# Two graph layers on one core: first picks masked through the spare half of their buffer, a new order of the work, and two of eight feature chunks scaled by VectorE

## The chip, the cores and the metric

The kernel runs on one core of one Trainium2 chip. The metric is the device time of one execution in microseconds (us). Of the kernel before, three timed runs gave 1172.84, 1173.34 and 1176.71 us, so their median is 1173.34 us.

The engines are called by the short names of the profile: PE is TensorE (matrix products), DVE is VectorE, ACT is ScalarE, POOL is GpSimd, and SP is SyncE, which here only issues DMAs.

## The reference

The input is x (4096 nodes by 256 numbers) and adj, a symmetric 4096 x 4096 table of booleans. Layer 0 takes, for each node, the first 16 neighbours by index (where a row has fewer than 16, `top_k` fills up with the lowest indices that are no neighbours), averages their features, and runs a two-layer perceptron; layer 1 is attention masked by adj:

```python
_, idx = jax.lax.top_k(fake_edge_mask.astype(jnp.float32), 16)
res = jnp.sum(x[idx], axis=1) / 16
out0 = jax.nn.relu((x + res) @ W1 + b1) @ W2 + b2          # 256 -> 512 -> 256
...
scores = jnp.where(adj.T, q @ k.T, -1e30)                  # q, k, v = states @ W.T
attn = jnp.where(adj.T, jax.nn.softmax(scores, axis=1), 0.0)
out1 = attn @ v
...
h = jnp.maximum(_layernorm(x), 0.0);  x = x + out0(h)
h = jnp.maximum(_layernorm(x), 0.0);  x = x + out1(h)
```

## The kernel before

**Blocks.** The 4096 nodes are cut into 8 blocks of 512. For each block b the first layer needs the picks: a 4096 x 512 table of bytes that says which nodes are among the first 16 neighbours of each node of the block. It stands in one half of `picked` (`picked[:, b % 2]`), in 8 column chunks of 4 tiles of 128 x 512; a chunk is loaded from adj (`load_cols`) and then ANDed with a mask of "still among the first 16" (`pick`, L441, DVE). PE multiplies each chunk with the features: `sum_picks(b, c)`, L1206, 16 products of 128 x 512 for the 4 tiles, 2 halves of the number (each feature is held as a high and a low float16) and 2 halves of the 256 features. `add_self` (L1216) adds the node's own feature. Then come `hid_high` (ACT, L881) and `hid_low` (DVE, L545), which split the sum into high and low; `up_all` (PE, L1227), `relu` (ACT, L887 and L888) with its low half on POOL (L372), `down` (PE, L1246), `add_residual` and the statistics (DVE, L551, L473), `turn_h2` (PE, L1256), `h_high` and `h_low` (ACT L909, DVE L562), and `project_q` and `project_v` (PE, L1266, L1277) with their four splits (ACT L920, L924, DVE L567, L571). PE does the tail of block b - 1 between the sums of block b.

**Masks of block 0.** PE counts edges over the 32 tiles of the block's columns, three products a tile (L1151, L1154, L1156) in two banks by turns; ACT turns each count into a mask (`near_first`, L853, 128 x 512). The mask goes to `near`, which holds two chunks, so chunk c waits for pick c - 2.

**Masks of blocks 1 to 7.** They come from the rows: DVE scans 128 rows of adj at a time (`scan(k, n)`, three pieces: L409, L413, and L422 with L424), ACT sums signs (`sum_signs(k)`, L876), PE turns the results round (`turn_pads`, L1176; `turn_reach`, L1184 and L1188), DVE writes the pads (`pad_rows`, L459), and ACT makes the masks of a chunk (`near_rows(b, c)`, L864 and L866, 128 x 1024 each). `turn_pads(b)` needs scan 4b - 1; `turn_reach(b)` needs `sum_signs(4b - 1)` and `pad_rows(b)`; `near_rows(b, 0)` needs `turn_reach(b)`; `near_rows(b, c)` needs the pick two chunks before it, as its buffer has two places.

**Features of block 0's stage.** Eight chunks of x: statistics on DVE (`ln0_a`, L473 to L485, two chunks at a time), the root on ACT (`ln0_std`, L827), its reciprocal on DVE (`ln0_b`), then on ACT four scaled ReLUs (`ln0_h`, L835) and a float16 copy (L840), then the low half on DVE (`split_h`, L466). The order in which PE takes them is `FIRST = (1, 2, 3, 4, 5, 6, 7, 0)`.

**Attention.** From the last block on, 16 steps for each block of queries; the change does not touch it.

**What sets the order.** There is no scheduler. Each engine runs its instructions in the order in which they are written (the lists of calls after the function definitions), and waits on counters (`wait_ge`). The sums of all blocks go to the same two PSUM banks, `agg = ps[:, 0:2, :]`, so the first product of a block waits until the sum before it is split:

```python
if first and b >= 1:
    pe.wait_ge(hid_lo, b)
```

SP issues all loads in one queue in written order: the columns of block 0, x, the first rows, the columns of block 1, then more rows, each further row buffer waiting for the scan that frees it. ACT issues the five loads of the weights after its first `ln0_h`.

## Time and profile before

| | us |
|---|---|
| median of the timed runs (3) | 1173.34 |
| the profiled execution, its own time | 1169.69 |
| its span, first to last instruction | 1167.9 |
| PE busy in it | 1096.9 (94%) |
| DVE busy | 881.9 (76%) |
| ACT busy | 684.5 (59%) |
| POOL busy | 359.5 (31%) |

The profile shows one execution. Its own time is 1.79 us over its span; all positions below are microseconds from the start of the span. A wait is named by the engine and the line that ended it. A busy share is modelled for PE, whose products overlap, so a PE product that runs at the lower clock shows as more busy time.

### The profile page before, as it was taken

Reading aid. Unit: us, or ns where it says so; the run is one execution under the profiler, and the core shown is the slowest. Engines: PE = TensorE matmul, PEld = TensorE weight load, DVE = VectorE, ACT = ScalarE, POOL = GpSimd, SP = SyncE. Lnnn points to the kernel's source line nnn. Section 1 sums busy time; section 2 is a strip of 40 time slices with the busy share of each in tenths; the row PEclk is TensorE's granted clock in tenths of the full one; section 3 lists DMA queues with packets and bytes.
Section 4 is the critical chain, followed back from the end, with each engine's and each line's share of the span. In section 5 each row is a group of like instructions: output and inputs, shape, how many; then the busy total and the mean of one; then the engine's idle time right before and its main releaser. Section 6 shows DMA issues by size and latency. Waiting matters only on the chain.

```text
span 1167.9 us, 19698 instructions
## 1 busy us (share of the span) xinstructions
PE 1096.9 (94%) x6933; PEld 672.1 (58%) x6933; DVE 881.9 (76%) x981; ACT 684.5 (59%) x719; POOL 359.5 (31%) x188
## 2 busy tenths in 40 slices
PE   5878888999999998989999999999999999999988
PEld 1234544544555555536666666666666666666677
DVE  4568876779676413899888889889889889889880
ACT  4776586666877634436555555554555555465474
POOL 0002110102031021015443543543544434434464
PEclk8898999999999999999999999999999999999999
DMA  9312323242422121210001102102002002002010
GB/s 336 128 39 88 118 99 120 110 167 74 144 73 91 54 72 55 82 64 28 22 24 48 62 18 66 42 27 72 27 27 72 27 27 81 18 27 63 0 36 19
DMA packets 66649, 80.13 MB, mean 69 GB/s; under 512 B 4016, under 2 KB 50480, under 8 KB 66608
## 3 DMA queue, kind: packets, MB, share of 16 engines
q1 hardware_dynamic: 25200, 48.90, 12.5%
q10 hardware_dynamic: 41408, 30.68, 8.1%
q8 instruction: 26, 0.43, 0.1%
q14 instruction: 15, 0.12, 0.0%
HBM read 66.98 MB, written 12.58 MB: 68 GB/s over the span
## 4 chain that ended last, share of the span: by engine, by line
issue 66%; POOL 22%; PE 6%; ACT 2%; DVE 2%; POOLq 1%; ACTq 0%; DMA 0%; DVEq 0%
POOL region L384 17%; POOL region L372 3%; POOL region L369 2%; PE ps L1380 1%; PE ps L1382 1%; PE ps L1381 1%; PE ps L1151 1%; ACT v_lo L835 1%; ACT region L853 1%; PE ps L1206 1%; PE ps L1156 1%; PE ps L1154 1%; DVE region L473 0%; DVE region L413 0%; DVE region L466 0%
## 5 line engine op out<-in xcount | busy, mean ns | idle before, releaser
L384 POOL TENSOR_TENSOR region<-region 128x1024 f16<-128x1024 f32 x128 | 295.0, 2305 | 399.4 <-ACT region L1111 399.3
L1110 ACT ACTIVATE region<-region 128x1024 f16 (+1 forms) x128 | 135.1, 1056 | 289.7 <-DVE region L742 280.3
L1380 PE MATMUL ps<-v_hi,region 128*128 (+1 forms) x1024 | 280.6, 274 | 4.4 <-ACT region L1123 4.4
L1382 PE MATMUL ps<-v_hi,region 128*128 (+1 forms) x1024 | 280.1, 274 | 0.0
L1381 PE MATMUL ps<-v_lo,region 128*128 (+1 forms) x1024 | 279.5, 273 | 0.0
L1365 PE MATMUL ps<-region,kT_hi 128*128 (+1 forms) x1024 | 262.9, 379 | 7.7 <-DVE region L707 4.0
L1206 PE MATMUL ps<-region 128*128 128x512 fp8e4 x1024 | 232.8, 385 | 12.2 <-DVE region L466 7.3
L707 DVE SCALAR_TENSOR_TENSOR region<-region,ps 128x512 f32 (+2 forms) x256 | 168.3, 681 | 54.6 <-PE ps L1365 51.5
L720 DVE TENSOR_TENSOR region<-region 128x1024 f32<-128x1024 f32 x112 | 179.3, 1601 | 20.2 <-DVE region L707 14.8
L1206 PEld LDWEIGHTS ps<-region 128*128 128x128 f16 x1024 | 100.4, 99 | 134.2 <-issue 11.6
L1365 PEld LDWEIGHTS ps<-region,kT_hi 128*128 (+1 forms) x1024 | 99.8, 98 | 109.9 <-issue 10.3
L742 DVE TENSOR_TENSOR region<-region,ps 128x1024 f32 (+1 forms) x128 | 153.5, 1211 | 12.3 <-PE ps L1394 12.3
L1365 PE MATMUL ps<-region,kT_lo 128*128 (+1 forms) x512 | 152.3, 379 | 0.0
L1111 ACT ACTIVATE region<-region 128x1024 f32 (+1 forms) x128 | 133.3, 1041 | 0.0
L955 ACT ACTIVATE region<-region 128x2048 uint8<-128x2048 uint8 x64 | 121.0, 1895 | 4.8 <-DVE region L707 3.7
L1380 PEld LDWEIGHTS ps<-v_hi,region 128*128 128x128 f16 x1024 | 100.2, 98 | 29.8 <-ACT region L1123 3.7
L1381 PEld LDWEIGHTS ps<-v_lo,region 128*128 128x128 f16 x1024 | 100.5, 98 | 23.3 <-issue 0.3
L1382 PEld LDWEIGHTS ps<-v_hi,region 128*128 128x128 f16 x1024 | 100.2, 98 | 13.1
L441 DVE TENSOR_TENSOR region<-region 128x512 uint32<-128x512 uint32 x64 | 50.5, 797 | 70.4 <-ACT region L866 59.7
L369 POOL TENSOR_TENSOR region<-region 128x1024 f32<-128x1024 f32 x8 | 20.4, 2548 | 239.0 <-DMA region<-in_x 145.3
L372 POOL TENSOR_TENSOR region<-region 128x512 f16<-128x512 f32 x32 | 41.4, 1304 | 157.7 <-ACT region L888 157.3
L1365 PEld LDWEIGHTS ps<-region,kT_lo 128*128 (+1 forms) x512 | 50.1, 98 | 60.4
(119 smaller groups left out, 1060.9 us busy)
## 6 DMA issues: line engine op xcount, KB each, us to landing
region<-in_adj_cols SPq DMA_DIRECT2D x64, 256.0 KB, 5.4
region<-in_adj ACTq DMA_DIRECT2D x64, 256.0 KB, 2.7
region<-in_adj SPq DMA_DIRECT2D x28, 512.0 KB, 3.4
x_scratch<-region ACTq DMA_DIRECT2D x8, 512.0 KB, 2.6
q_scratch<-region ACTq DMA_DIRECT2D x8, 512.0 KB, 3.4
region<-q_scratch SPq DMA_DIRECT2D x8, 512.0 KB, 4.2
region<-x_scratch SPq DMA_DIRECT2D x8, 512.0 KB, 3.4
out<-region SPq DMA_DIRECT2D x8, 512.0 KB, 3.0
```

The lines of the kernel that those rows point to most:

```text
L384: nc.gpsimd.tensor_tensor(p_lo[:, slot], p_f[:, slot % 2], p_hi[:, slot], ALU.subtract).then_inc(p_ready, 1)
L707: nc.vector.scalar_tensor_tensor(ring_tile[:, n % RING * 2 + u, :], no_edge[:, jb % NMASK, 2 * (r % 2) + u], NEG, sc[:, bank, :], ALU.mult ...
L720: nc.vector.tensor_tensor(run_max, run_max, ring[:, n % RING], ALU.max).then_inc(maxed, 1)
L742: nc.vector.tensor_tensor(place, place, mc.unsqueeze(1).to_broadcast([P, 2, BLK]), ALU.subtract).then_inc(shifted, 1)
L955: nc.scalar.activation(slot, slot, ACT.Copy, scale=-1.0, bias=1.0).then_inc(flipped, 1)
L1110: nc.scalar.activation(p_hi[:, slot], place, ACT.Exp)
L1111: nc.scalar.activation(p_f[:, slot % 2], place, ACT.Exp).then_inc(exp_done, 1)
L1206: nc.tensor.matmul(agg[:, d, :], half[:, c * E + e, d * P:(d + 1) * P], picked8[:, b % 2, c * E + e, :], start=(first and e == 0 and half ...
L1365: last = nc.tensor.matmul(sc[:, bank, :], kT[s][:, d, bass.ts(tile, P)], q_in[:, i % 2, w, d, :], start=(n == 0), stop=(n == 5))
L1380: nc.tensor.matmul(acc[:, e, 0:D + 1], hi, v_hi[:, tile, 0:D + 1], start=first, stop=False)
L1381: nc.tensor.matmul(acc[:, e, 0:D], hi, v_lo[:, tile, :], start=False, stop=False)
L1382: last = nc.tensor.matmul(acc[:, e, 0:D + 1], lo, v_hi[:, tile, 0:D + 1], start=False, stop=final)
```

## The change

It has five parts.

1. In block 0 ACT writes the masks into the other half of `picked` (`picked[:, 1]`), which has room for all 8 chunks, and no longer waits for picks. The loads of block 1's columns, which go to that half, now wait each for the pick that has read the mask there. The loads of the weights move from ACT to SP: two before those columns, three behind them.
2. The masks and counts come first on ACT and the features after them; SP loads in another order.
3. For the last two of the eight chunks of features DVE does scale and shift (`scale_first`, four 128 x 256 operations a chunk), ACT only the ReLU into float16, and `split_h` takes the maximum with 0 again in its subtraction.
4. The sum of block 0 goes to other PSUM banks than those of blocks 1 to 7, so block 1's first sum no longer waits for `hid_low(0)`. PE turns pads and reach before the last chunk's sum of block 0.
5. The written orders on DVE, ACT and PE are new in all blocks; `w_low(0)` and `w_low(1)` move from inside block 1 to the end of block 0.

```diff
+SCALED = (6, 7)
-        agg = ps[:, 0:2, :]
+        agg = [pa[:, 0:2, :]] + [ps[:, 0:2, :]] * (NB - 1)
+            for n, w in enumerate((W1, W2)):
+                load_w(n, w)
             for c in range(NB):
+                sp.wait_ge(picks_ready, c + 1)
                 load_cols(1, c)
+            for n, w in enumerate((Wq, Wk, WvT)):
+                load_w(n + 2, w)
...
+                masks = picked32[:, 1, c * E:(c + 1) * E, :] if b == 0 else near32[:, g % 2]
-                nc.vector.tensor_tensor(tiles, tiles, near32[:, g % 2], ALU.bitwise_and).then_inc(picks_ready, 1)
+                nc.vector.tensor_tensor(tiles, tiles, masks, ALU.bitwise_and).then_inc(picks_ready, 1)
...
+            def scale_first(i):
+                dve.wait_ge(h_ready, i - LN + 1)
+                order.wait()
+                for e in range(E):
+                    last = nc.vector.tensor_scalar(h_f[i % LN][:, e, :], x_in[i][:, e, :], rstd[:, i % LN, e:e + 1],
+                                                   nbias[:, i % LN, e:e + 1], ALU.mult, ALU.add)
+                last.then_inc(scaled, 1)
...
             def ln0_h(i):
+                if i in SCALED:
+                    act.wait_ge(scaled, SCALED.index(i) + 1)
+                    nc.scalar.activation(h_hi[:, f * E:(f + 1) * E, :], h_f[i % LN],
+                                         ACT.Relu).then_inc(h_hi_ready, 1)
+                    return
...
             def near_first(c):
-                if c >= 2:
-                    act.wait_ge(picks_ready, c - 1)
-                    last = nc.scalar.activation(near[:, c % 2, e, :], far[:, t % 2, :], ACT.Relu, scale=-256.0,
+                    last = nc.scalar.activation(picked[:, 1, t, :], far[:, t % 2, :], ACT.Relu, scale=-256.0,
...
-                if first and b >= 1:
+                if first and b >= 2:
                     pe.wait_ge(hid_lo, b)
...
-            for n in range(NB):
+            for n in range(NB - 1):
                 sum_picks(0, FIRST[n])
-            add_self(0)
             turn_pads(1)
             turn_reach(1)
+            sum_picks(0, FIRST[NB - 1])
+            add_self(0)
```

The three places at which the order matters most. First PE at the end of block 0. Before: L1206 are the sums, L1216 adds the node itself, L1176 turns the pads, L1184 and L1188 turn the reach, and L1227 is `up_all`.

```order
L1206 MATMUL ps<-region 128x512 [waits padded,picks_ready,h_ready]
L1216 MATMUL ps<-ident,region 128x128 [waits consts_ready]
L1176 MATMUL ps<-ident,region 16x128 [waits padded,near_ready,counted]
L1184 MATMUL ps<-ident,step 128x512 [waits padded,summed]
L1188 MATMUL ps<-ident,region 128x128 x8
L1206 MATMUL ps<-region 128x512 [waits hid_lo,padded,picks_ready]
L1206 MATMUL ps<-region 128x512 [waits picks_ready]
L1227 MATMUL ps<-region 128x512 [waits hid_lo,w_lo]
```

Changed: the same instructions are L1263, L1273, L1233, L1241, L1245 and L1284.

```order
L1233 MATMUL ps<-ident,region 16x128 [waits near_ready,padded,counted,consts_ready]
L1241 MATMUL ps<-ident,step 128x512 [waits padded,summed]
L1245 MATMUL ps<-ident,region 128x128 x8
L1263 MATMUL ps<-region 128x512 [waits padded,picks_ready,h_ready]
L1273 MATMUL ps<-ident,region 128x128 x16
L1263 MATMUL ps<-region 128x512 [waits padded,picks_ready]
L1263 MATMUL ps<-region 128x512 [waits picks_ready]
L1284 MATMUL ps<-region 128x512 [waits hid_lo,w_lo]
```

The turns stand ahead of the last sum of block 0, and the first sum of block 1 has lost its wait for `hid_lo`.

Second DVE at the end of block 1. Before: L562 is `h_low(0)`, between the first and the second piece of scan 7 (L409; L413, L422, L424); then `pad_rows(2)` (L459), `hid_low(1)` (L545), the first pick of block 2 (L441), `q_low(0)` (L567) and `v_low(0)` (L571).

```order
L409 SCALAR_TENSOR_TENSOR region<-region 128x1024 [waits summed,rows_loaded1]
L562 TENSOR_TENSOR kT_lo<-ps,kT_hi 128x2x512 [waits h2T_hi]
L413 SCALAR_TENSOR_TENSOR region<-region 128x1024 [waits dve_order]
L422 TENSOR_TENSOR region<-region 128x16 [waits dve_order,pads_turned]
L424 TENSOR_TENSOR region<-region 128x16 [waits dve_order]
L459 SCALAR_TENSOR_TENSOR region<-ps,region 16x512 [waits cols_loaded0_0,pads_turned]
L545 SCALAR_TENSOR_TENSOR region<-ps,region 128x1024 [waits hid_hi,padded]
L441 TENSOR_TENSOR region<-region 128x512 [waits cols_loaded0_0,near_ready]
L567 TENSOR_TENSOR region<-ps,region 128x1024 [waits q_hi]
L571 TENSOR_TENSOR v_lo<-ps,v_hi 128x1024 [waits v_hi_s]
```

Changed: `h_low(0)` is L599, scan 7 L419 to L434, `hid_low(1)` L582, `pad_rows(2)` L470, `q_low(0)` L604, the pick L452, `v_low(0)` L608.

```order
L599 TENSOR_TENSOR kT_lo<-ps,kT_hi 128x2x512 [waits h2T_hi]
L419 SCALAR_TENSOR_TENSOR region<-region 128x1024 [waits summed,rows_loaded1]
L423 SCALAR_TENSOR_TENSOR region<-region 128x1024 [waits dve_order]
L432 TENSOR_TENSOR region<-region 128x16 [waits dve_order,pads_turned]
L434 TENSOR_TENSOR region<-region 128x16 [waits dve_order]
L582 SCALAR_TENSOR_TENSOR region<-ps,region 128x1024 [waits hid_hi]
L470 SCALAR_TENSOR_TENSOR region<-ps,region 16x512 [waits cols_loaded0_0,pads_turned]
L604 TENSOR_TENSOR region<-ps,region 128x1024 [waits q_hi,padded]
L452 TENSOR_TENSOR region<-region 128x512 [waits cols_loaded0_0,near_ready]
L608 TENSOR_TENSOR v_lo<-ps,v_hi 128x1024 [waits v_hi_s]
```

`h_low(0)` stands ahead of the whole of scan 7, `hid_low(1)` ahead of `pad_rows(2)`, and `q_low(0)` ahead of the first pick of block 2.

Third ACT in block 2. Before: L876 is `sum_signs(8)`, L864 with L866 a `near_rows`, here those of chunks 5 and 6 ahead of the first ReLU of block 1 (L887, L888).

```order
L864 ACTIVATE region<-ps,region 128x1024 [waits picks_ready,reach_turned]
L866 ACTIVATE region<-ps,region 128x1024
L876 ACTIVATE region<-region 128x2048 [waits reach_turned,counted]
L864 ACTIVATE region<-ps,region 128x1024 [waits picks_ready,reach_turned]
L866 ACTIVATE region<-ps,region 128x1024
L887 ACTIVATE region<-ps,region 128x512 [waits up_done]
L888 ACTIVATE region<-ps,region 128x512
```

Changed: `sum_signs(8)` is L909, then the `near_rows` of chunk 4 alone (L897, L899) stands ahead of the ReLUs (L920, L921).

```order
L909 ACTIVATE region<-region 128x2048 [waits reach_turned,counted]
L897 ACTIVATE region<-ps,region 128x1024 [waits picks_ready,reach_turned]
L899 ACTIVATE region<-ps,region 128x1024
L920 ACTIVATE region<-ps,region 128x512 [waits up_done]
L921 ACTIVATE region<-ps,region 128x512
```

The ReLUs moved up past two masks; in blocks 4 to 7 they moved up past one `sum_signs`, and in block 2 PE turns the pads one sum later than before.

## Rows read from the trace of the kernel before

**Rows 1.** Busy time by stage: stretch, its length, engines busy (xcount), PEclk, DMA, GB/s.

```profile
0.00:92.33 92.33, 61.44 (x251) 22.99 (x252) 53.16 (x103) 62.78 (x93) 2.72 (x20) 0.92 0.52 176
92.33:147.18 54.85, 50.63 (x286) 27.24 (x286) 46.03 (x50) 32.42 (x39) 11.20 (x6) 0.95 0.26 90
147.18:205.48 58.30, 51.22 (x274) 27.00 (x275) 42.16 (x48) 42.90 (x50) 7.05 (x5) 0.91 0.32 107
205.48:257.79 52.31, 48.49 (x275) 26.07 (x273) 40.43 (x45) 35.54 (x42) 7.09 (x5) 0.97 0.34 120
257.79:354.58 96.79, 92.82 (x549) 51.06 (x547) 72.76 (x83) 71.32 (x84) 18.25 (x10) 1.00 0.33 112
354.58:401.95 47.37, 46.34 (x276) 25.55 (x274) 26.63 (x34) 31.18 (x37) 7.09 (x5) 1.00 0.17 60
401.95:1167.90 765.95, 746.01 (x5034) 492.21 (x5031) 600.71 (x622) 408.41 (x377) 306.05 (x137) 1.00 0.14 43
```

**Rows 2.** Timeline of ACT, counts: start, length, engine line, [idle before, releaser].

```profile
14.73 1.28 ACT L827 ACT_TABLE_LOAD   x1
16.02 0.30 ACT L827 ACTIVATE region<-region,eps_col 128x8 f32<-128x8 f32 x1
20.83 1.27 ACT L853 ACTIVATE region<-ps,region 128x512 uint8<-128x512 f32 x2 [4.50 <-DVE region L441]
...
45.90 1.27 ACT L853 ACTIVATE region<-ps,region 128x512 uint8<-128x512 f32 x2 [0.41 <-PE ps L1156]
47.50 1.33 ACT L853 ACTIVATE region<-ps,region 128x512 uint8<-128x512 f32 x2 [0.33 <-PE ps L1156]
```

**Rows 3.** Timeline of ACT, one chunk of features.

```profile
48.97 2.07 ACT L835 ACTIVATE v_lo<-kT_hi,region 128x256 f32<-128x256 f32 x4
51.07 1.04 ACT L840 CAST region<-v_lo 128x1024 f16<-128x1024 f32 x1
```

**Rows 4.** Timeline of DVE, features: statistics, split, scan, split.

```profile
53.29 2.70 DVE L473 BATCH_NORM_STATS2 region<-kT_lo 128x6 f32<-128x256 f32 x8
...
56.68 1.22 DVE L466 TENSOR_TENSOR region<-v_lo,region 128x1024 f16<-128x1024 f32 x1
57.82 2.28 DVE L409 TENSOR_TENSOR_SCAN region<-region 128x1024 bf16<-128x1024 uint8 x1
...
62.82 1.22 DVE L466 TENSOR_TENSOR region<-v_lo,region 128x1024 f16<-128x1024 f32 x1
```

**Rows 5.** Timeline of PE, last sums of block 0, first of block 1.

```profile
78.13 7.08 PE L1206 MATMUL ps<-region 128*128 128x512 fp8e4 x32 [0.19 <-DVE region L466]
...
92.33 9.69 PE L1206 MATMUL ps<-region 128*128 128x512 fp8e4 x32 [4.22 <-DVE region L545]
```

**Rows 6.** Timeline of DVE, start of block 1: weight splits, then two picks.

```profile
92.92 0.69 DVE L582 CAST region<-region 128x1024 f16<-128x1024 f32 x1
93.64 1.23 DVE L584 TENSOR_TENSOR region<-region 128x1024 f16<-128x1024 f32 x1
...
96.65 3.44 DVE L441 TENSOR_TENSOR region<-region 128x512 uint32<-128x512 uint32 x2
```

**Rows 7.** Timeline of PE, end of block 1 and first sum of block 2.

```profile
140.49 0.39 PE L1176 MATMUL ps<-ident,region 128*16 128x128 f16 x4 [3.71 <-DVE region L424]
...
147.18 3.63 PE L1206 MATMUL ps<-region 128*128 128x512 fp8e4 x16 [0.28 <-DVE region L441]
```

**Rows 8.** Timeline of ACT, end of block 1: signs, hidden sum, half a mask.

```profile
140.47 1.91 ACT L876 ACTIVATE region<-region 128x2048 bf16<-128x2048 bf16 x1 [5.93 <-DVE region L424]
...
142.38 1.00 ACT L881 ACTIVATE region<-ps 128x1024 f16<-128x1024 f32 x1
144.28 1.11 ACT L864 ACTIVATE region<-ps,region 128x1024 uint8<-128x1024 f32 x1 [0.89 <-PE ps L1188]
```

**Rows 9.** Timeline of PE, the two long waits in block 2.

```profile
170.48 8.22 PE L1246 MATMUL ps<-region 128*128 128x256 f16 x48 [3.71 <-POOL region L372]
...
185.31 0.39 PE L1176 MATMUL ps<-ident,region 128*16 128x128 f16 x4 [3.15 <-DVE region L424]
```

More of the change, by code:

```diff
@@ L502, in ln0_b @@
                 dve.wait_ge(ln0_std_done, c // 2 + 1)
-                scale(c % LN, 2).then_inc(ln0_scale, 1)
+                ins = scale(c % LN, 2)
+                order.mark(ins) if c == 6 else ins.then_inc(ln0_scale, 1)
+            scan(0, 0)
             ln0_a(0)
-            scan(0, 0)
+            scan(0, 1)
+            scan(0, 2)
             ln0_b(0)
@@ L523, in _ @@
             pad_first()
+            split_h(0)
             split_h(1)
             ln0_a(4)
+            scan(2, 0)
             split_h(2)
-            scan(2, 0)
+            ln0_b(4)
             scan(2, 1)
@@ L593, in _ @@
             scan_all(4)
+            pick(1, 4)
             w_low(2)
@@ L596, in _ @@
             w_low(4)
-            pick(1, 4)
+            scan_all(5)
             pick(1, 5)
-            scan_all(5)
+            pick(1, 6)
             add_residual(0)
@@ L659, in _ @@
             scan(17, 2)
-            h_low(2)
             pick(4, 2)
@@ new lines, in _ @@
+            for c in range(HC):
+                relu(0, c)
+            sum_signs(4)
+            near_rows(1, 5)
+            near_rows(1, 6)
+            sum_signs(5)
+            near_rows(1, 7)
+            weights_high()
+            act.wait_ge(w_lo, 5)
+            std_h(0)
+            store_x1(0)
+            relu_h(0)
+            load_xres(1)
+            sum_signs(6)
+            h_high(0)
+            sum_signs(7)
+            hid_high(1)
+            near_rows(2, 0)
+            q_high(0)
@@ new lines, in _ @@
+            near_rows(2, 1)
+            v_high(0)
+            store_q(0)
+            near_rows(2, 2)
+            near_rows(2, 3)
+            sum_signs(8)
+            near_rows(2, 4)
+            for c in range(HC):
+                relu(1, c)
+            sum_signs(9)
+            near_rows(2, 5)
+            near_rows(2, 6)
+            sum_signs(10)
+            near_rows(2, 7)
+            std_h(1)
+            store_x1(1)
+            relu_h(1)
+            load_xres(2)
+            sum_signs(11)
@@ new lines, in _ @@
+            near_rows(3, 0)
+            h_high(1)
+            hid_high(2)
+            near_rows(3, 1)
+            q_high(1)
+            v_high(1)
+            near_rows(3, 2)
+            store_q(1)
+            near_rows(3, 3)
+            sum_signs(12)
+            near_rows(3, 4)
+            for c in range(HC):
+                relu(2, c)
+            sum_signs(13)
+            near_rows(3, 5)
+            near_rows(3, 6)
+            sum_signs(14)
+            near_rows(3, 7)
+            sum_signs(15)
@@ L1025, in _ @@
+            std_h(2)
+            store_x1(2)
+            relu_h(2)
+            load_xres(3)
+            near_rows(4, 0)
+            sum_signs(16)
+            h_high(2)
+            near_rows(4, 1)
+            near_rows(4, 2)
+            hid_high(3)
+            sum_signs(17)
+            q_high(2)
+            v_high(2)
+            store_q(2)
+            near_rows(4, 3)
+            for b in range(4, NB):
+                more = b < NB - 1
                 near_rows(b, 4)
                 near_rows(b, 5)
-                if b == 2:
-                    sum_signs(8)
-                    near_rows(b, 6)
-                else:
-                    near_rows(b, 6)
-                    sum_signs(13 if b == 3 else 4 * b + 2)
+                near_rows(b, 6)
@@ L1035, in _ @@
                 near_rows(b, 7)
-                if b == 2:
-                    sum_signs(9)
-                    sum_signs(10)
-                elif b == 3:
-                    sum_signs(14)
-                    sum_signs(15)
-                else:
-                    sum_signs(4 * b + 3)
-                    sum_signs(4 * b + 4)
+                sum_signs(4 * b + 2)
+                sum_signs(4 * b + 3)
+                if more:
+                    near_rows(b + 1, 0)
                 std_h(b - 1)
@@ L1324, in _ @@
                 sum_picks(b, 4)
+                if b == 3:
+                    turn_pads(b + 1)
+                sum_picks(b, 5)
                 if b == 2:
```

200 lines of the change are left out of this document (82 added, 118 removed).

## Prediction

> **What bounds the kernel now.** I read the stages first, then the order of each engine at the places where PE stands still, then the changed order. The stages [rows 1] say where there is anything to win. The last row, block 7 and the attention, is 766 of the 1168 us, PE busy for 746 of them, and no instruction in it is moved. Block 6 shows what a block costs when almost nothing is late: 47.37 us, PE busy 46.34. That is my floor for a block. Against it block 2 has 11.96 us too many (58.30 - 46.34), block 3 5.97, blocks 4 and 5 together 4.11 (96.79 - 92.68), block 6 1.03: 23.1 us in all. Part of this is waiting, part the clock: in block 2 the granted clock is 0.91 on average and PE shows 51.22 us busy for the same products, so 4.9 us of its excess are products at 1.2 instead of 2.4 GHz. Block 0 takes 92.33 us with PE busy for 61.44, so it is bound by something else: the counts wait 4.50 us for a pick on DVE [rows 2], then PE's sums wait for features, and the first sum of block 1 waits 4.22 us for the split of block 0's sum [rows 5].
>
> **Block 0.** *Counts.* ACT reads one tile in 0.80 us (47.50 - 45.90, over two tiles) [rows 2]. The eighth read is done when the table load starts, at 14.73. Without the waits for picks 24 reads remain, 19.2 us, and two roots with one table load, 1.28 + 0.30 + 0.30: the last read ends at 35.8 instead of 48.83 (47.50 + 1.33). The picks themselves then lie beside the counts. In SP's queue less stands ahead of each chunk of columns than before, so I charge nothing for loads; the weights, biases and later rows now stand behind the waits for picks, the last of which comes at about 37, 20 us before scan 3 wants its rows.
>
> *Features.* Before, ACT had made one chunk before the counts ended; now it starts all at 36. A chunk is 2.07 + 1.04 us [rows 3], so two are done at 42.1 and DVE's second split at 43.3. From there DVE should have no wait, and it sets the pace: two statistics at 3.39 (56.68 - 53.29), scans 2 and 3 at 5.00 (62.82 - 57.82), six splits at 1.14 (57.82 - 56.68) [rows 4], together 23.6. New are eight scalings of 128x256. The trace has none. From above, a 128x256 statistic is 2.70/8 = 0.34 us [rows 4]; from below, a quarter of the 128x1024 copy, 0.17 [rows 6]. They are 1.4 to 2.7 us; I take 2.7, the row of the same shape. With the two short reciprocals the last split ends at 43.3 + 27 = 70 to 71. On ACT the two lighter chunks save 2 x 2.07 us, but ACT is no longer last.
>
> *End.* Split 5, the third from the end, is done at about 68.7. PE then has three sums at 3.5 (7.08/2) [rows 5], the turns with `pad_rows` between them, 1.8, and `add_self`, 0.9: 81.9. DVE has finished `pad_rows` at 77 and does the two weight splits (2 x 1.92) [rows 6] until 80.8, where the first mask of block 1 lies ready since about 80. Then the pick. But the weight splits are also what POOL's first addition waits for, and in the trace the two picks behind those splits took 3.44 us together [rows 6]; so the pick costs 0.7 to 2.8 and block 1 starts at 82 to 84. I take 82.7, 9.6 us earlier than 92.33. The Trainium skill (SBUF — State Buffer, section on the two separate sides) says DVE and GpSimd hold a shared pair of ports for a whole instruction and the other one blocks; the stretched picks agree. By it alone block 1 would start at the late end, 84.
>
> *Clock.* PE waits about 3.4 us ahead of three of the sums, since two splits are 6.9 apart and a sum takes 3.5. After the 4.22 us wait two sums took 9.69 instead of 7.08 [rows 5]; shorter ones may pass. So the last sums lose 0 to 2.6; I take 1.3. The Trainium skill (TensorE: Matmul & The Clock Gate, section on oscillation) says waits between bursts of products put the clock back down, so that each burst pays for it anew; that speaks against a paced block 0, and by it the term is 2.6. Block 0 in all: -9.6 + 1.3 = **-8.3**.
>
> **Block 1.** Scan 7 ended 140.49 - 92.33 = 48.2 us after the block's first sum [rows 5, 7]. The two weight splits, 3.8, leave this stretch: 44.3. A wait of DVE for `turn_h2` arises, since `h_low(0)` now stands ahead of the whole of scan 7 (some 3.5 us), and waits for masks of about the same sum go. Behind scan 7 the new order is a longer chain. Before: 147.18 - 140.49 = 6.7 [rows 7]. Now one after the other: signs 1.91, hidden high 1.00 [rows 8], hidden low 1.2 (as a split [rows 4]), pads 0.7 (as the shortest of [rows 6]), reach 0.6, mask 2 x 1.05 [rows 8], q high 1.0, q low 1.2, pick 0.7, which is 10.4; with a little for the hand-overs 10.8. So the block takes 55.1 instead of 54.85: **+0.3**. This is the place where the change loses.
>
> **Block 2.** Two waits stood here, 3.71 for POOL's low halves of the ReLUs ahead of `down` and 3.15 for scan 11 at the turn of the pads [rows 9]. The first goes: the ReLUs stand two masks (4 us) earlier on ACT. At the second PE now does one more sum first and arrives 31.5 us after the block's start (six sums 20.9, up and down 10.6). DVE has by then to do four scans (20.0), three splits (3.6), seven picks (4.8) and the residual with its statistics (3.3, about one statistics step of [rows 4]), 31.7, and waits some 4 for ACT's masks: 35.7. So a wait of 4.2 stays, with 0 to 2.6 of slow products behind it, half taken: -11.96 + 4.2 + 1.3 = **-6.5**.
>
> **Block 3.** Here three scans instead of four come before the turn of the pads. By the same count scan 15 ends about 20 us after the block's start and PE arrives at 28. So the floor can be reached, -5.97; from 0 to that, I take **-5**.
>
> **Blocks 4 to 6.** 5.1 us over the floor [rows 1]. The turn of the pads waits for the last mask of the block on ACT, and one `sum_signs` (1.91) [rows 8] no longer stands ahead of the ReLUs and that mask; the wait in block 6, 1.03, is shorter than that. From 0 to -5.1, I take **-4.5**. Block 7 and the attention: 0, for the order there stays and the last wait, for masks loaded by DMA, too.
>
> **Sum.** -8.3 + 0.3 - 6.5 - 5 - 4.5 = -24.0. The profiled execution's own time is 1169.7, 3.6 under the median of the timed runs; from its own time the sum gives 1145.7, from the median, against which the changed kernel will be timed, 1149.3. I say 1149, own range 1141 to 1157 (ends of the terms: -32 to -16).
>
> **Rivals.**
> *The waits only move.* Blocks 2 to 6 keep their 23.1 us of excess at other places, since ACT and DVE have the same work in each block and only its order is new; block 0's gain stays. 1173.3 - 8.3 + 0.3 = 1165, 1158 to 1169. For it: block 1 above, where the chain got longer; DVE is busy for 72 and 77% of blocks 2 and 3. Against: it is only 56% in block 6, and every wait of [rows 9] has an instruction moved out of its way.
> *The gain of block 0 does not come.* If the features are not held to DVE's pace but fall in a row of waits between ACT and DVE (a root or a sign waits for DVE, DVE for the next copy), 8 to 10 us more in block 0 undo it, since ACT now starts all features after the counts: 1170 to 1173, no change. Against: ACT's list up to the last chunk sums to under 30 us after 36.
> *Slower.* The scan that the turn of the pads waits for ends a whole scan late. In blocks 4 to 6 it now comes behind two picks, with POOL's additions beside it. PE would wait 5.0 in each of blocks 2 to 6 and lose 2.6 to the clock: 5 x 7.6 = 38 instead of 23.1, +14.9, and with -8.0 from blocks 0 and 1 1180. It decides from 6.2 us a block on ((23.1 + 8.0)/5), 3.6 of waiting with the slow products behind it. For it: block 2 comes near (4.2). Against: in blocks 3 to 6 DVE has 23 to 44% idle time.
>
> **How the numbers follow.** Forecast 0.58, waits only move 0.26, no gain in block 0 0.07, slower 0.09. Measurements of this kernel tell 0.3%, 3.5 us, from no change. The first two cases are faster: 0.84; the third is the same: 0.07; slower 0.09. The range reaches from the low end of the forecast, 1141, to 1167 in the second case, which leaves out its upper end and the last two cases.
>
> **What would show it.** The last count's read ends at 36 and the sums of block 0 wait for L492 and L488, not for ACT; the first sum of block 1 starts at 82 to 84 with no wait for L582; the first sum of block 2 waits some 2.6 us for its pick and comes 55 us later; one wait of about 4 us for scan 11 in block 2; block 3 near 46.5; no wait at L1233 in blocks 4 to 6. I am wrong if DVE waits for ACT in block 0 between 44 and 70, if the first sum of block 1 starts after 86, or if blocks 2 and 3 together still take over 105 us.

## The result, and the profile after

| | before | after |
|---|---|---|
| median of the timed runs, us | 1174.11 (4 runs) | 1142.07 (4 runs) |
| lowest to highest, us | 1172.84 to 1176.71 | 1141.44 to 1144.06 |
| the profiled execution, its own time, us | 1169.69 | 1141.44 |
| its span, us | 1167.9 | 1139.7 |

The changed kernel takes 0.9727 of the time, with a 95% interval from 0.9706 to 0.9749: 32 us less. Run twice more beside the kernel before, it took 1141.85 (0.9734, 0.9712 to 0.9757) and 1141.45 us (0.9723, 0.9697 to 0.9749). The forecast was 1149.

The two traces account for 28.2 of the 32 us. The profiled execution of before lies under all its timed runs (from 1170.23 us in all calls), those of after (1141.44, 1140.97 and 1143.21) among theirs. So 3.8 us of the gain lie in executions of before that no trace shows. In all calls the shortest timed execution of before, 1170.23 us, has a mean granted clock of 0.982 and the longest, 1177.73, of 0.976, so the clock is a part of it.

The stages of after, cut as in [rows 1]: at the first sum of blocks 1, 2, 3, 4, 6 and 7. Stretch, length, busy time of PE, PEld, DVE, ACT and POOL, granted clock, DMA share, GB/s:

```profile
0.00:80.55 80.55, 59.20 (x251) 22.43 (x252) 57.73 (x113) 57.24 (x83) 3.69 (x21) 0.96 0.54 181
80.55:135.82 55.27, 47.99 (x288) 26.60 (x286) 41.74 (x48) 35.75 (x44) 9.03 (x6) 1.00 0.39 134
135.82:185.46 49.64, 46.54 (x274) 25.40 (x275) 43.34 (x45) 34.99 (x42) 10.88 (x5) 1.00 0.32 109
185.46:231.73 46.27, 46.27 (x275) 25.52 (x273) 42.66 (x47) 40.03 (x47) 8.95 (x5) 1.00 0.31 105
231.73:325.89 94.16, 92.69 (x549) 51.03 (x547) 75.18 (x83) 72.83 (x86) 21.78 (x10) 1.00 0.39 133
325.89:372.43 46.54, 46.34 (x276) 25.53 (x274) 26.28 (x34) 31.52 (x37) 10.65 (x5) 1.00 0.16 56
372.43:1139.70 767.27, 747.63 (x5034) 492.41 (x5031) 601.10 (x622) 409.00 (x377) 306.29 (x137) 0.99 0.14 43
```

Against [rows 1]: block 0 -11.8, block 1 +0.4, block 2 -8.7, block 3 -6.0, blocks 4 to 6 -3.5, block 7 and the attention +1.3. In blocks 1 to 6 the granted clock is 1.00; before it fell to 0.91 in block 2.

**Block 0.** The counts on ACT end without waits for picks; L886 is what L853 was in [rows 2], L871 what L835 was in [rows 3] (start, length, what, [idle before, releaser]):

```profile
33.47 1.33 ACT L886 ACTIVATE region<-ps,region 128x512 uint8<-128x512 f32 x2 [0.27 <-PE ps L1213]
34.94 2.07 ACT L871 ACTIVATE v_lo<-kT_hi,region 128x256 f32<-128x256 f32 x4
```

The last count is read at 34.8 instead of 48.8. Then DVE sets the pace. Its timeline, the second split, one chunk of scalings, and the last three splits:

```profile
41.17 1.22 DVE L492 TENSOR_TENSOR region<-v_lo,region 128x1024 f16<-128x1024 f32 x1 [1.83 <-ACT region L875]
60.73 1.38 DVE L479 TENSOR_SCALAR v_lo<-kT_lo,region 128x256 f32<-128x256 f32 x4
66.00 1.22 DVE L492 TENSOR_TENSOR region<-v_lo,region 128x1024 f16<-128x1024 f32 x1
67.14 2.35 DVE L488 SCALAR_TENSOR_TENSOR region<-v_lo,region 128x1024 f16<-128x1024 f32 x2
```

From 42.3 to 69.5 DVE waits only once, 0.27 us for a root. PE's timeline at the end of the block, as in [rows 5]:

```profile
67.28 7.08 PE L1263 MATMUL ps<-region 128*128 128x512 fp8e4 x32 [3.28 <-DVE region L492]
75.55 0.38 PE L1241 MATMUL ps<-ident,step 128*128 128x512 f16 x1 [0.87 <-DVE region L470]
76.20 3.62 PE L1263 MATMUL ps<-region 128*128 128x512 fp8e4 x16
80.55 7.07 PE L1263 MATMUL ps<-region 128*128 128x512 fp8e4 x32
```

The 32 products (two sums) behind a wait of 3.28 us take 7.08 us, so the clock is at its upper level, 2.4 GHz (at 1.2 they show longer, as below). The block's first three sums, behind a wait of 4.15 us, did lose the clock (48 products in 13.41 us instead of 10.52), but PE then waited for DVE's splits all the same. Block 1's first sum starts at 80.55 with no wait, where [rows 5] had 4.22 us and then 9.69 for two sums.

**End of block 1.** DVE's and PE's timelines, places as in [rows 7]:

```profile
118.72 1.22 DVE L599 TENSOR_TENSOR kT_lo<-ps,kT_hi 128x1024 f16<-128x1024 f32 x1 [3.63 <-ACT kT_hi L942]
133.94 1.23 DVE L604 TENSOR_TENSOR region<-ps,region 128x1024 f16<-128x1024 f32 x1 [4.13 <-ACT region L953]
```

```profile
125.07 0.39 PE L1233 MATMUL ps<-ident,region 128*16 128x128 f16 x4 [3.09 <-DVE region L434]
129.95 0.38 PE L1241 MATMUL ps<-ident,step 128*128 128x512 f16 x1 [1.79 <-DVE region L470]
135.82 7.08 PE L1263 MATMUL ps<-region 128*128 128x512 fp8e4 x32 [2.39 <-DVE region L452]
```

DVE idles 3.6 us with scan 7 still to do, because `h_low(0)` now stands ahead of it; then PE waits three times for DVE, 7.3 us in all.

**Blocks 2 and 4.** PE's waits there, the first two at the places of [rows 9]; then POOL's timeline and DVE's scans beside it in block 2:

```profile
156.31 5.51 PE L1303 MATMUL ps<-region 128*128 128x256 f16 x48 [1.29 <-POOL region L382]
170.53 0.39 PE L1233 MATMUL ps<-ident,region 128*16 128x128 f16 x4 [1.80 <-DVE region L434]
252.19 0.39 PE L1233 MATMUL ps<-ident,region 128*16 128x128 f16 x4 [1.27 <-DVE region L434]
```

```profile
149.43 2.29 POOL L382 TENSOR_TENSOR region<-region 128x512 f16<-128x512 f32 x2 [31.92 <-ACT region L921]
151.97 4.29 POOL L382 TENSOR_TENSOR region<-region 128x512 f16<-128x512 f32 x2 [0.24 <-ACT region L921]
```

```profile
144.67 2.28 DVE L419 TENSOR_TENSOR_SCAN region<-region 128x1024 bf16<-128x1024 uint8 x1
146.99 2.35 DVE L423 TENSOR_TENSOR_SCAN region<-region 128x1024 bf16<-128x1024 uint8 x1
...
152.20 3.17 DVE L419 TENSOR_TENSOR_SCAN region<-region 128x1024 bf16<-128x1024 uint8 x1
155.41 3.00 DVE L423 TENSOR_TENSOR_SCAN region<-region 128x1024 bf16<-128x1024 uint8 x1
```

The 3.3 us by which block 2 exceeds the floor of 46.34 are the two waits, 1.29 and 1.80, and 0.2 of products. Where a scan and POOL's low halves meet, both are longer: the pair 4.29 instead of 2.29, the scan 6.2 instead of 4.6.

### The profile page after: what moved, and what is told of

Same layout as the page of the kernel before. It is cut to its first block, busy times and chain, and to the rows that moved or that the text cites. A ratio compares the mean times of both kernels' runs of the same rounds, so it can differ in the third digit from the quotient of the medians.

```text
span 1139.7 us, 19697 instructions
## 1 busy us (share of the span) xinstructions
PE 1086.7 (95%) x6933; PEld 668.9 (59%) x6933; DVE 888.0 (78%) x989; ACT 681.4 (60%) x711; POOL 371.3 (33%) x188
## 4 chain that ended last, share of the span: by engine, by line
issue 66%; POOL 22%; PE 6%; ACT 3%; DVE 2%; POOLq 1%; DMA 0%; DVEq 0%; ACTq 0%
POOL region L394 18%; POOL region L382 3%; POOL region L379 2%; PE ps L1437 1%; PE ps L1439 1%; PE ps L1438 1%; ACT region L886 1%; ACT v_lo L871 1%; PE ps L1263 1%; PE ps L1208 1%; PE ps L1213 0%; DVE region L423 0%; PE ps L1211 0%; DVE region L492 0%; ACT region L875 0%
## 5 line engine op out<-in xcount | busy, mean ns | idle before, releaser
L1263 PE MATMUL ps<-region 128*128 128x512 fp8e4 x1024 | 229.8, 382 | 13.8 <-DVE region L492 11.4
L1263 PEld LDWEIGHTS ps<-region 128*128 128x128 f16 x1024 | 100.0, 99 | 132.6 <-DVE region L492 13.4
L382 POOL TENSOR_TENSOR region<-region 128x512 f16<-128x512 f32 x32 | 51.8, 1632 | 153.5 <-ACT region L921 153.4
L897 ACT ACTIVATE region<-ps,region 128x1024 uint8<-128x1024 f32 x56 | 62.6, 1118 | 26.6 <-PE ps L1245 15.6
```

The lines of the kernel that those rows point to most:

```text
L1263: nc.tensor.matmul(agg[b][:, d, :], half[:, c * E + e, d * P:(d + 1) * P], picked8[:, b % 2, c * E + e, :], start=(first and e == 0 and ha ...
```

## The experiments

Each kernel starts from the changed kernel, unless it says otherwise, and its ratio is to the kernel before, timed beside it on the same chip. Theory: the gain is a sum of parts, earlier counts (block 0), a place of its own for the sums (block 0 to 1), and the new orders (blocks 2 to 6). Rival: the time is set by one engine's total work in a stage, so a part undone is made up elsewhere.

**The changed kernel again**, beside the three kernels below that change the scaling, the end of block 1, or both.

> The changed kernel itself, timed beside the three others of this call so that differences of 2 to 8 us can be read. Expected 1142 us.

Measured: 1141.85 us, the same stages to 0.1 us (block 2 from 135.76, block 4 from 231.65). The trace repeats.

**Old orders from block 1 on.** The lists of calls on DVE, ACT and PE from block 1 on are those of before; block 0 stays as changed, with `w_low(0)` and `w_low(1)` at its end.

```diff
             pick(1, 0)
+            hid_low(0)
             pick(1, 1)
-            hid_low(0)
...
```

> Undoes one part: block 0 as changed (masks, counts first, scalings, second place for its sums), but from block 1 on all engines keep the order of the kernel before (VectorE's last two splits of weights stay at the end of block 0). Theory A, the two halves of the change add up: block 0 about 80 us, blocks 2 to 6 as long as before (58, 52 and 144 us in place of 50, 46 and 141 us, 18 us more), block 1 up to 4 us shorter than before, since its end had no long wait there: 1154 to 1160 us. Rival B, the waits of blocks 2 to 6 came from the late start of block 1 (VectorE was behind) and go with it, whatever the order: 1142 to 1146 us.

Measured: 1160.68 us, ratio 0.9883 (0.9852 to 0.9915). The stage row of block 2, then PE's waits at the end of block 1 and in block 2:

```profile
138.57:197.79 59.22, 51.06 (x273) 26.88 (x274) 42.16 (x48) 42.87 (x50) 7.05 (x5) 0.91 0.28 92
```

```profile
129.39 0.60 PE L1202 MATMUL ps<-ident,region 128*16 128x128 f16 x4 [3.70 <-DVE region L434]
...
161.86 7.14 PE L1272 MATMUL ps<-region 128*128 128x256 f16 x48 [3.70 <-POOL region L382]
176.69 0.59 PE L1202 MATMUL ps<-ident,region 128*16 128x128 f16 x4 [4.24 <-DVE region L434]
```

Both waits of [rows 9] are back, with the lower clock behind them, although block 2 starts 8.6 us earlier than before. From its block 2 to the first scores the kernel takes 304.75 us (443.32 - 138.57), before 303.39 (450.57 - 147.18), after 284.94 (420.76 - 135.82). So the orders of blocks 2 to 6 are worth about 19 of the 32 us, and the earlier start alone does not remove a wait there: rival B falls. Block 1 takes 55.0 us as before, so theory A's "up to 4 shorter" missed: scan 7 ends 45.8 us into the block instead of 48.2, but behind the wait for it the granted clock is 0.72, before 1.00, and from there to block 2's first sum pass 9.2 us instead of 6.7.

**Masks only, on the kernel before.**

```diff
             for c in range(NB):
+                sp.wait_ge(picks_ready, c + 1)
                 load_cols(1, c)
...
+                masks = picked32[:, 1, c * E:(c + 1) * E, :] if b == 0 else near32[:, g % 2]
...
-                if c >= 2:
-                    act.wait_ge(picks_ready, c - 1)
...
-                    last = nc.scalar.activation(near[:, c % 2, e, :], far[:, t % 2, :], ACT.Relu, scale=-256.0,
+                    last = nc.scalar.activation(picked[:, 1, t, :], far[:, t % 2, :], ACT.Relu, scale=-256.0,
```

> One part alone, on the kernel before: the masks of block 0 go into the spare half of picks, so that ScalarE no longer waits for picks there (the loads of picks of block 1 then wait for the picks of block 0). All orders, the scalings and the place of the sums are those of before. Theory A, the masks are what the whole gain of block 0 starts from: counts are read 5 to 6 us earlier, and the features on ScalarE follow at once: block 1 starts at 86 to 87 us in place of 92.3 us, about 1168 us. Rival B: in the order of before the features of ScalarE and VectorE set the pace by themselves, and the last chunk is as late as it was: 1172 to 1174 us.

Measured: 1166.23 us, ratio 0.9935 (0.991 to 0.9959). The last count's read and the first sum of block 1, on ACT and PE:

```profile
40.74 1.33 ACT L853 ACTIVATE region<-ps,region 128x512 uint8<-128x512 f32 x2 [0.27 <-PE ps L1156]
```

```profile
85.56 9.87 PE L1206 MATMUL ps<-region 128*128 128x512 fp8e4 x32 [4.22 <-DVE region L547]
```

The counts end 6.8 us earlier (42.1 against 48.8) and block 1 starts 6.8 us earlier, one for one: theory A. The wait of 4.22 us for `hid_low` and the slow sums behind it stay as they were in [rows 5].

**Masks back in two places, the rest as changed.** Two short square roots on ACT (`ln0_std`) also stand one mask earlier, since the masks now wait for picks.

```diff
-                masks = picked32[:, 1, c * E:(c + 1) * E, :] if b == 0 else near32[:, g % 2]
+                masks = near32[:, g % 2]
...
+                if c >= 2:
+                    act.wait_ge(picks_ready, c - 1)
...
-                    last = nc.scalar.activation(picked[:, 1, t, :], far[:, t % 2, :], ACT.Relu, scale=-256.0,
+                    last = nc.scalar.activation(near[:, c % 2, e, :], far[:, t % 2, :], ACT.Relu, scale=-256.0,
```

> Undoes one part: the masks of block 0 go back into the two places of near, so that ScalarE waits for a pick before it writes the third mask and each later one (two small square-root calls on ScalarE stand one mask earlier, since the picks now hold them up). Theory: the last counts are read at about 41 us instead of 34.8 us, and all that hangs on them in block 0 (clips of the features, splits, last sums) comes 6 to 7 us later: about 1148 us, block 1 starting at about 87 us. Rival: ScalarE only changes the place of its waits, as it has waited 2.7 and 1.6 us for VectorE at 62 to 65 us, and VectorE's row of scalings and splits absorbs the rest: block 1 starts at about 82 us, 1143 us.

Measured: 1151.71 us, ratio 0.9819 (0.9789 to 0.9849), some 10 us over the changed kernel. Its last count, on ACT:

```profile
41.27 1.33 ACT L888 ACTIVATE region<-ps,region 128x512 uint8<-128x512 f32 x2 [0.33 <-PE ps L1215]
```

It ends 7.8 us later than in the changed kernel, and the last sum of block 0 starts 7.8 us later too (83.99 against 76.20). Again one for one; the time lost is 2 us more than that in the medians, within the spread of the runs of both. The rival, that DVE's row absorbs it, falls.

**ACT scales all eight chunks.**

```diff
-SCALED = (6, 7)
+SCALED = ()
...
-            scale_first(6)
...
-            scale_first(7)
```

> The changed kernel, but ScalarE scales all eight chunks again, none by VectorE. Theory (VectorE paces the features of block 0, since its chain from the second split to the last has no wait): VectorE gets rid of 2 x 1.30 us ahead of split 5, which then ends at 64.5 instead of 67.1; ScalarE's longer work, 2 x 2.1, fits into its waits of 2.7 and 1.6 us, and only the last split comes later (70.0 instead of 69.5), which the product engine does not wait for. So the first sum of block 1 starts at about 78 instead of 80.55 and the kernel is 2 to 2.6 us FASTER, 1139.5. Rival (ScalarE paces the features, and handing it less work is what shortened block 0): 3 to 4 us slower, 1145 to 1146.

Measured: 1139.54 us, ratio 0.9714 (0.9692 to 0.9737), 2.3 under the changed kernel beside it. PE's last pair of sums ahead of the turns:

```profile
65.03 7.08 PE L1261 MATMUL ps<-region 128*128 128x512 fp8e4 x32 [0.50 <-DVE region L492]
```

They start 2.25 us earlier than in the changed kernel (67.28), with 0.5 us of waiting instead of 3.28. The eight scalings stood in DVE's row, the one that sets the pace, and took work from ACT, which has time. This part of the change costs 2.3 us.

**One place for all sums.**

```diff
-        agg = [pa[:, 0:2, :]] + [ps[:, 0:2, :]] * (NB - 1)
+        agg = [ps[:, 0:2, :]] * NB
...
-                if first and b >= 2:
+                if first and b >= 1:
```

> Undoes one part: all blocks sum in the same two banks, so the first sum of block 1 waits until VectorE has read the sums of block 0 (hid_low(0), which ended at 83.74 us, where that sum started at 80.55 without a wait). Theory A, TensorE sets the end of block 1: the start of block 1 slips by about 3.3 us and stays slipped, about 1145 us. Rival B, VectorE sets the end of block 1 (TensorE waits 3.1 us for a scan and 1.8 and 2.4 us for VectorE at that end already): the sums start 3.3 us later, those waits shrink by as much, block 2 starts at 135.8 us as it does now, and the time stays at about 1142 us.

Measured: 1148.12 us, ratio 0.978 (0.9746 to 0.9814). PE's timeline, last sums of block 0 and first of block 1:

```profile
67.53 9.85 PE L1263 MATMUL ps<-region 128*128 128x512 fp8e4 x32 [3.28 <-DVE region L492]
```

```profile
86.92 8.70 PE L1263 MATMUL ps<-region 128*128 128x512 fp8e4 x32 [3.18 <-DVE region L582]
```

The wait of 3.2 us is there, the sums behind it take 1.6 us more at the lower clock, and the waits at the end of block 1 (3.09, 1.79, 2.39) are unchanged, so nothing is made up by then: theory A, at 4.8 instead of 3.3 us. Another 2.8 us are the first row: the same wait as in the changed kernel, and here the clock fell. Block 2 starts 8.0 us later in all; up to the first scores 1.3 of them are made up (427.47 against 420.76).

**Turns after the last sum.**

```diff
-            turn_pads(1)
-            turn_reach(1)
             sum_picks(0, FIRST[NB - 1])
             add_self(0)
+            turn_pads(1)
+            turn_reach(1)
```

> Moves one step: the pads and the reach of block 1 are turned on TensorE after the last sum of block 0 and its own feature, as in the kernel before, not ahead of them. Theory A: the chain turn of pads, pads on VectorE, turn of reach, masks, first pick then ends about 3 us later than the first sum of block 1 could start, so block 1 starts at 83 to 84 us in place of 80.6 us and the time is about 1145 us. Rival B: VectorE sets the end of block 1, so block 2 starts at 135.8 us all the same: about 1142 us.

Measured: 1148.04 us, ratio 0.9776 (0.9746 to 0.9806).

```profile
84.71 9.98 PE L1263 MATMUL ps<-region 128*128 128x512 fp8e4 x32 [3.54 <-DVE region L452]
```

Block 1 waits 3.54 us for its first pick: theory A. The 32 products behind that wait take 9.98 us instead of 7.07, so 2.9 us more go to the lower clock, and block 2 starts 7.1 us later. In block 0 the clock fell too (16 products behind the wait of 3.09 us took 6.53 instead of 3.63), but that cost nothing: the next wait for DVE shrank from 3.28 to 0.38 us.

**The changed kernel a third time**, for that clock.

> The changed kernel as it is, for its clock in block 0. Three of its variants (one place of sums, turns late, old orders of blocks) showed the last sums of block 0 at the lower clock after the same two waits of 3.1 and 3.3 us for splits that left the clock whole in both profiles of this kernel, and lost 2.9 us there. Theory A, that loss comes by chance in single executions, this kernel's too: its time lies anywhere between 1140 and 1145 us, and its profile may show 7.1 us or 9.9 us for the 32 sums behind the second wait. Rival B, the loss belongs to those variants: 7.1 us, and 1142 us within 1.

Measured: 1141.45 us (1139.43 to 1143.21). Its 32 products behind 3.28 us of waiting take 7.08 us, as in the other two profiles, which fits rival B. Other kernels speak against it. The one with DVE's old end of block 1 (below) leaves block 0 as it is, and still its 16 products behind the wait of 3.09 us took 5.03 us instead of 3.63; masks in two places (5.31) and the two later changes together (48 products in 12.22 instead of 10.52) lost the clock there as well, while the kernel with short POOL work kept it behind both waits. So what decides it stays open.

In another place the rows explain why the profiles of this one kernel differ. DVE's scan and POOL's addition in block 3, first in the first profile, then in this one:

```profile
220.78 4.49 DVE L419 TENSOR_TENSOR_SCAN region<-region 128x1024 bf16<-128x1024 uint8 x1
220.75 2.36 POOL L379 TENSOR_TENSOR region<-region 128x1024 f32<-128x1024 f32 x1 [17.94 <-DMA region<-in_x]
```

```profile
220.75 2.28 DVE L419 TENSOR_TENSOR_SCAN region<-region 128x1024 bf16<-128x1024 uint8 x1
220.94 4.24 POOL L379 TENSOR_TENSOR region<-region 128x1024 f32<-128x1024 f32 x1 [18.16 <-DMA region<-in_x]
```

Whichever begins first keeps its length, and the other takes some 2 us more. PE then waits 1.27 us for DVE's next scan in block 4 in the first case, 0.39 in the second.

**DVE's end of block 1 as before.**

```diff
+            scan(7, 0)
             h_low(0)
-            scan_all(7)
-            hid_low(1)
+            scan(7, 1)
+            scan(7, 2)
             pad_rows(2)
+            hid_low(1)
+            pick(2, 0)
             q_low(0)
-            pick(2, 0)
             v_low(0)
```

> The changed kernel, but VectorE's order at the end of block 1 as in the kernel before: h_low(0) behind the first piece of scan 7, pad_rows(2) ahead of hid_low(1), the first pick of block 2 ahead of q_low(0). Theory (the chain behind scan 7 sets the end of block 1, and the wait of VectorE for turn_h2 ahead of scan 7 is dead time): scan 7 ends 2.3 us earlier, the turn of the reach comes after project_q without a wait, and the first pick of block 2 comes 2.2 us earlier behind its mask: first sum of block 2 at 129.5 to 131.7 instead of 135.82, kernel 4 to 6 us faster, 1136 to 1138. Rival (block 1 is bound by VectorE's sum of work, so an earlier start of block 2 only lengthens the wait for scan 11 there): no change, 1141 to 1142.

Measured: 1136.51 us, ratio 0.9697 (0.9674 to 0.972), 5.3 under the changed kernel beside it. PE's waits from the turn of the pads on:

```profile
124.26 0.39 PE L1235 MATMUL ps<-ident,region 128*16 128x128 f16 x4 [1.59 <-DVE region L434]
130.95 3.63 PE L1265 MATMUL ps<-region 128*128 128x512 fp8e4 x16 [0.28 <-DVE region L452]
135.91 3.63 PE L1265 MATMUL ps<-region 128*128 128x512 fp8e4 x16 [1.33 <-DVE region L452]
```

The three waits of 3.09, 1.79 and 2.39 become 1.59, none and 0.28; block 1 takes 49.7 us. Block 2 then takes 51.7 instead of 49.6 and gives 2 us back: its second sum waits 1.33 us for a pick, and the wait for POOL grows from 1.29 to 1.89. So the traces show 3.5 us in blocks 1 and 2, the runs 5.3. The three moves of this edit were not run one by one. Beside the scalings, the new order of this place is the other loss in the change.

**Both, ACT's scaling and the old end of block 1.** The two edits above together.

> Both edits together. Theory: the two gains lie in different blocks and add, 6 to 8.5 us faster than the changed kernel, 1133.5 to 1136. Rival (block 2 takes one of them back through the wait for scan 11, 1.8 us before): 4 us faster, 1138.

Measured: 1135.79 us, ratio 0.9688 (0.9664 to 0.9712): in the runs 0.7 better than the end of block 1 alone. In the trace the first scores come 7.5 us earlier than in the changed kernel (412.89 against 420.37), and the attention took longer in that execution, so the two parts add up as far as the blocks go: each alone brought them 3.2 us earlier (417.17 and 417.19).

**And the second pick of block 2 ahead of `v_low(0)`.**

```diff
-            v_low(0)
             pick(2, 1)
+            v_low(0)
```

> The changed kernel with ScalarE scaling all chunks, VectorE's order of before at the end of block 1, and one step more: the second pick of block 2 stands ahead of the low half of v on VectorE, as its mask was ready at 129.3 us where VectorE waited 1.7 us for v. Theory: the wait of 1.33 us of the second sum of block 2 goes, and VectorE's row of scans starts 0.6 us earlier: 0.6 to 1.3 us less than the 1135.8 us without that step, 1134.5 to 1135.2 us. Rival: the wait of 1.9 us for GpSimd and of 1.8 us for a scan later in block 2 grow by as much: 1135.8 us.

Measured: 1132.31 us, ratio 0.9647 (0.9622 to 0.9672), the fastest kernel of the study. Block 2 takes 51.10 instead of 51.71; the wait of 1.33 is gone and the next has grown from 1.88:

```profile
148.07 5.51 PE L1303 MATMUL ps<-region 128*128 128x256 f16 x48 [2.78 <-POOL region L382]
```

So inside block 2 theory and rival share it, 0.6 us. The 3.5 us against the kernel without this step compare two chips and are more than the trace shows: its first scores come 1.3 us earlier (411.56 against 412.89), and 1.1 of that lies in block 0, where the other execution lost the clock.

**Shorter work on POOL.** POOL makes the low halves of the ReLUs of blocks 1 to 7 for 64 of 512 numbers only (the second argument is that width).

```diff
-            with pool.Fori(0, NB) as b:
-                post(b)
+            post(0)
+            with pool.Fori(1, NB) as b:
+                post(b, BLK // 8)
```

> The changed kernel in which GpSimd makes the low halves of the ReLUs of blocks 1 to 7 for 64 of 512 numbers only (the rest of the computation of these low halves is left out). In the changed kernel the second pair of these in block 2 took 4.29 us beside a scan of VectorE, whose two pieces took 3.17 and 3.00 us in place of 2.28 and 2.35; TensorE then waited 1.29 us for GpSimd and 1.80 us for the next scan. Theory, the two engines hold each other up where they meet: the scan takes 2.28 and 2.35 us, the wait for GpSimd goes, VectorE gains 2 to 3 us there and the wait for scan 11 goes too; block 2 takes 46.4 to 47 us in place of 49.64, block 4 46.6 in place of 47.6, in all 3 to 4 us less than 1142: 1138 to 1139 us. Rival, the scan is long there by itself or by the DMAs, and VectorE is late by its own order: the wait for GpSimd goes, but scan and wait for scan 11 stay or grow to 3.1 us: 1141 to 1142 us.

Measured: 1143.9 us, ratio 0.9749 (0.9729 to 0.9769). First the four low halves of block 2 as one group of the trace (ns, shortest, median, longest), then DVE's scan beside them, then PE:

```profile
L382 POOL TENSOR_TENSOR region<-region x4: 292/676/2275, 150.5 to 155.3; 128x64 f16<-128x64 f32 x4
```

```profile
151.52 2.28 DVE L420 TENSOR_TENSOR_SCAN region<-region 128x1024 bf16<-128x1024 uint8 x1
153.84 2.46 DVE L424 TENSOR_TENSOR_SCAN region<-region 128x1024 bf16<-128x1024 uint8 x1
```

```profile
136.85 8.77 PE L1264 MATMUL ps<-region 128*128 128x512 fp8e4 x32 [2.39 <-DVE region L453]
172.64 0.60 PE L1234 MATMUL ps<-ident,region 128*16 128x128 f16 x4 [2.66 <-DVE region L435]
```

Half of the theory held: the scan is back at 2.28 and 2.46, the wait for POOL is gone, and blocks 4 to 6 take 46.28, 46.27 and 46.27 us. The wait of 1.27 in block 4 has gone too, but most of it is not due to the shorter work: here too the scan in block 3 began ahead of POOL's addition, as in the third profile above, which left 0.39. Half of it fell: the wait for scan 11 grew to 2.66, since DVE, now free earlier, waits for ACT's masks (2.40, 1.31 and 1.00 us), and ACT had waited 1.29 us for one of the short POOL operations. In this kernel it is ACT's masks, and no longer the length of the scan, that hold DVE's row up; and 2.8 us go to the lower clock behind the two waits (32 products in 8.77 and 16 in 4.72 us), so that block 2 takes 52.0 us and the time is no shorter than the changed kernel's.

## Why the prediction came out as it did

The direction, the place of each gain and the order of their size were as forecast; two steps failed as mechanisms, the wait for POOL in block 2 that was to go and the lack of waits in blocks 4 to 6. The time was 7 us under the forecast, only 1 us inside the lower end of the range. In the traces the sum was -28.2 instead of -24.0; the base, the median, carries the other 3.8 us told of above, which no step of the prediction holds.

- **Block 0: -8.3 forecast, -11.8 measured.** The mechanism held: counts without waits, then DVE's row without a wait from the second split on (27 us forecast, 27.2 measured, the scalings at 0.34 us each as taken). Three terms were mis-sized. The counts ended at 34.8, not 35.8. The clock term of 1.3 was 0 behind these waits in this kernel's three profiles, but not in all of its variants; as the runs do not show what decides it, this part of the gain is luck. And the first pick was not stretched; DVE's and POOL's timelines show why:

```profile
79.17 0.69 DVE L452 TENSOR_TENSOR region<-region 128x512 uint32<-128x512 uint32 x1
80.62 2.00 DVE L452 TENSOR_TENSOR region<-region 128x512 uint32<-128x512 uint32 x1 [0.77 <-ACT region L899]
```

```profile
79.57 2.50 POOL L379 TENSOR_TENSOR region<-region 128x1024 f32<-128x1024 f32 x1 [76.22 <-DVE region L499]
```

  POOL's addition began 0.4 us after the first pick, so the stretch fell on the second, which nobody waits for. Block 1 started when PE was free, at 80.55, not at 82.7. Of the parts of the change, the order of the loads and of the counts ahead of the features was not run alone.
- **Two rules of the Trainium skill.** By the Trainium skill (SBUF — State Buffer, section on the two separate sides) DVE and GpSimd hold a shared pair of ports by turns, each for a whole instruction. The late end, 84, that the prediction drew from it was not reached, but the traces agree with the rule: a POOL operation on 64 numbers took 0.29 us where no scan ran and 2.28 beside a scan piece of 2.28. By the Trainium skill (TensorE: Matmul & The Clock Gate, section on oscillation) waits between bursts put the clock back down. The 2.6 us drawn from it did not come in this kernel behind waits of 3.09 and 3.28; in the kernel with one place for the sums 2.8 us came behind the second of the same two waits.
- **Block 1: +0.3 forecast, +0.4 measured**, for the reason given: scan 7 ended 44.5 us into the block (44.3 forecast), and the longer chain behind it took 10.8 (10.8). The run with the old order there shows what it costs, 5.3 us net.
- **Block 2: -6.5 forecast, -8.7 measured.** The wait for scan 11 was put at 4.2 and was 1.8, and no clock was lost (1.3 forecast). But the wait for POOL, which was to go, stayed at 1.29: the ReLUs came earlier, and POOL's second pair then met a scan. This step failed as a mechanism; with short POOL work that wait went, and the scan was as short as elsewhere. The two errors hide each other: scan 11 ended 1.0 us earlier than forecast (34.7 us into the block), and PE, held up by POOL, came 1.4 later to it. The first sum's wait for its pick, 2.6 forecast, was 2.39.
- **Block 3: -5 forecast, -6.0 measured**, the floor.
- **Blocks 4 to 6: -4.5 forecast, -3.5 measured.** "No wait at L1233" missed in block 4: 1.27 us, after the scan in block 3 that POOL's addition held up (4.49 us instead of 2.28). In the third profile of the same kernel, where the scan began first, it was 0.39.
- **Block 7 and attention: 0 forecast, +1.3 measured.** The first scores waited in both kernels (3.29 before, 2.98 after), but only after at the lower clock. The four products take 1.87 us, before 1.02, and all 12 up to the next `up_all` take 4.24, before 2.59:

```profile
420.76 1.87 PE L1422 MATMUL ps<-region,kT_hi 128*128 128x512 f16 x4 [2.98 <-DVE region L582]
```

- **The rivals.** "The waits only move" is refuted by the blocks: the excess over the floor in blocks 2 to 6 is 4.9 us after (49.64 + 46.27 + 94.16 + 46.54 minus five times 46.34), 23.1 before. The gain of block 0 came, and no scan was a whole length late.

## What to carry to other kernels

Here an earlier start did not remove the waits of a stage that repeats; the order in which each engine's list lets the others go on did, and that was 19 of 32 us. Before work is shifted to a second engine, look which engine's row sets the pace: the two chunks given to DVE cost 2.3 us because DVE was the one. And where an order gets shorter in one place, read the chain that ends the stage in time order: three waits of 7.3 us in block 1 stood behind an order that put splits ahead of a scan, of the pads and of a pick, and going back to the old order took most of them away.

## What the runs showed of the hardware that was not expected

- DVE's scans and POOL's additions hold each other up as whole instructions: POOL's pair 4.29 instead of 2.29 us, a scan 6.2 instead of 4.6, and a POOL operation eight times smaller still took up to 2.28 us beside a scan. Which one pays is a matter of who begins first: with POOL 0.03 us ahead the scan piece took 4.49 us, with the scan 0.19 us ahead POOL's addition took 4.24. So one kernel can differ by 0.9 us of waiting from execution to execution.
- The same waits of PE were followed by either level of the clock. Behind 3.09 us in block 0, 16 products took 3.63 us in the three profiles of the changed kernel and 5.03, 5.31 and 6.53 in three of its variants. Behind the next wait, 3.28 us, 32 products took 7.08 in four profiles (three of the changed kernel, and the one with short POOL work) and 9.85 and 9.81 in two (one place for the sums, old orders). What decides it is open. Such a loss costs nothing where PE would wait for DVE next in any case.
